# Token tiles of an audio tower: the routing weights' last five operations on POOL, and one-hot rows with the expert innermost in fp16

### What is the reference?

```python
scores = softmax(xf @ w_cls.T)                    # T x 64
_, topk_idx = top_k(scores + bias, 8)
w = take_along_axis(scores, topk_idx)
w = w / (w.sum(-1, keepdims=True) + 1e-20) * 1.5
routed = topk_idx < 32
w_r, w_z = where(routed, w, 0), where(routed, 0, w)
...                                               # slot of each token in its expert's list of 256
routed_out = einsum('tk,tkh->th', w_r, y_exp)
out = routed_out * (1.0 + w_z.sum(-1, keepdims=True))
```

### Which lines change?

In the tile steps, the sum of the chosen weights, its inverse, the two factors and the scaled row (five operations on VectorE) are made on POOL: the first two behind POOL's work for x, the other three ahead of its work for h. The inverse becomes a power of -1. The one-hot rows of the high digit are laid out with the expert innermost, as those of the low digit are. The rows of the table so come in another order, and the constants that pick from it are made for that order; same_half now also selects the expert. Behind the tiles, the partial sums are fp16 and the row of ones and zeros that widens them is stored in full width, in fp16. Set-up has three more operations on VectorE.

```diff
-        iota_hi1 = sb("iota_hi1", [P, GROUPS, EG, HI], F16)
+        iota_hi1 = sb("iota_hi1", [P, GROUPS, HI, EG], F16)
...
-        hot_hi = [sb(f"hot_hi{u}", [P, GROUPS, EG, HI], F16) for u in range(2)]
+        hot_hi = [sb(f"hot_hi{u}", [P, GROUPS, HI, EG], F16) for u in range(2)]
...
-        tbl_part = sb("tbl_part", [P, GROUPS, LO])
+        tbl_part = sb("tbl_part", [P, GROUPS, LO], F16)
...
-        same_hi, same_half = sb("same_hi", [P, HI8]), sb("same_half", [P, EG, HALVES], F16)
+        same_hi, same_half = sb("same_hi", [P, HI8, LO], F16), sb("same_half", [P, EG, HALVES], F16)
...
-            def weigh_rows(t):
+            def invert_weights(t):
 
                 if not has(t):
                     return
-                links = Links(pool, weight_links, (t.n - (TILES - 2)) * 4)
-                pool.wait_ge(route_links, t.n * 11 + 7 - (4 if final(t) else 0))
+                links = Links(pool, weight_links, t.n * 4)
+                pool.wait_ge(route_links, t.n * 7 + 7)
                 stand(pool)
                 links.chain(pool.tensor_scalar(wsum[0:R, :], wreal[0:R, :], wzero[0:R, :], 1e-20, ALU.add, ALU.add))
                 links.chain(pool.tensor_tensor(winv[0:R, :], wsum[0:R, :], minus_one[0:R, :], ALU.pow))
+
+            def weigh_rows(t):
+
+                if not has(t):
+                    return
+                links = Links(pool, weight_links, t.n * 4 + 2)
                 stand(pool)
                 links.chain(pool.tensor_scalar(wzn[0:R, :], wzero[0:R, :], winv[0:R, :], SCALE, ALU.mult, ALU.mult))
...
                 if not draining(s):
                     move_numbers(s + -4)
+                    invert_weights(s + -3)
                 rstd(s, t_links, var_t_ready, mv_t[:, 1:2], 1e-6, ve_t, rs_t, rs_t_ready)
...
                 rstd(s + -2, o_links, var_o_ready, mv_o[:, 1:2], 1e-5, ve_o, rs_o[s.slot(2)], rs_o_ready, mv_o[:, 0:1], nm_o, xf_ready)
+                if not draining(s):
+                    weigh_rows(s + -3)
                 rstd(s, h_links, var_h_ready, mv_h[:, 1:2], 1e-5, ve_h, rs_h, rs_h_ready, mv_h[:, 0:1], nm_h, hx_ready, rs1_h)
                 if draining(s):
                     move_numbers(s + -4)
-                if draining(s) and s.off > TILES:
+                    invert_weights(s + -3)
                     weigh_rows(s + -3)
...
                 def hot_high(self):
-                    self.hot(hot_hi, iota_hi1, hi1, 3, [R, GROUPS, EG, HI]).then_inc(hot_ready, 1)
-
-            def weigh_rows(route):
-
-                route.total()
-                route.invert_total()
-                route.zero_weight()
-                route.factor()
-                route.write()
+                    self.hot(hot_hi, iota_hi1, hi1, [R, GROUPS, HI, EG]).then_inc(hot_ready, 1)
...
-                links.chain(dve.tensor_scalar(same_hi[:, :], hi_at[:, :], part_hi_f[:, :], None, ALU.is_equal))
+                links.chain(dve.tensor_scalar(same_hi[:, :, :], hi_at[:, :, :], part_hi_f[:, :], None, ALU.is_equal))
                 links.chain(dve.tensor_scalar(same_half[:, :, :], half_at[:, :, :], part_half_f[:, :], None, ALU.is_equal))
+                links.chain(dve.tensor_tensor(same_half[:, :, :], same_half[:, :, :],
+                                              same_expert[:, :].unsqueeze(2).to_broadcast([P, EG, HALVES]), ALU.mult))
...
-            links.chain(dve.tensor_reduce(tbl_part[:, :, :], tmp_tbl.rearrange("p (g l e) -> p g l e", g=GROUPS, e=EG), AX.X, ALU.add))
+            links.chain(dve.tensor_reduce(tbl_part[:, :, :], tmp_tbl.rearrange("p (g l e) -> p g l e", g=GROUPS, e=EG), AX.X, ALU.max))
             wide = [P, GROUPS, HI8, LO]
             dve.tensor_tensor(tbl_wide[:, :, :, :], tbl_part[:, :, :].unsqueeze(2).to_broadcast(wide),
-                              same_hi[:, :].unsqueeze(1).unsqueeze(3).to_broadcast(wide), ALU.mult).then_inc(tbl_ready, 1)
+                              same_hi[:, :, :].unsqueeze(1).to_broadcast(wide), ALU.mult).then_inc(tbl_ready, 1)
```

More of the change, by code:

```diff
@@ L219, in audio_tower @@
         tbl_wide = sb("tbl_wide", [P, GROUPS, HI8, LO], F16)
-        part_i, part_hi, part_half = sb("part_i", [P, 1], I32), sb("part_hi", [P, 1], I32), sb("part_half", [P, 1], I32)
+        part_i, part_row = sb("part_i", [P, 1], I32), sb("part_row", [P, 1], I32)
+        part_hi, part_half = sb("part_hi", [P, 1], I32), sb("part_half", [P, 1], I32)
         part_hi_f, part_half_f = sb("part_hi_f", [P, 1]), sb("part_half_f", [P, 1])
-        hi_at, half_at = sb("hi_at", [P, HI8]), sb("half_at", [P, EG, HALVES])
-        same_hi, same_half = sb("same_hi", [P, HI8]), sb("same_half", [P, EG, HALVES], F16)
+        hi_at, half_at, expert_at = sb("hi_at", [P, HI8, LO], F16), sb("half_at", [P, EG, HALVES]), sb("expert_at", [P, EG])
+        same_hi, same_half = sb("same_hi", [P, HI8, LO], F16), sb("same_half", [P, EG, HALVES], F16)
         slot_row = sb("slot_row", [P, E * HALVES], U32)
@@ L519, in _ @@
             pool.iota(iota_lo[:, :, :, :], pattern=[[0, GROUPS], [1, LO], [0, EG]], base=0, channel_multiplier=0, **fits).then_inc(made, 1)
-            pool.iota(iota_hi1[:, :, :, :], pattern=[[0, GROUPS], [0, EG], [1, HI]], base=1, channel_multiplier=0, **fits).then_inc(made, 1)
+            pool.iota(iota_hi1[:, :, :, :], pattern=[[0, GROUPS], [1, HI], [0, EG]], base=1, channel_multiplier=0, **fits).then_inc(made, 1)
             pool.iota(rank_at[:, :], pattern=[[1, E]], base=0, channel_multiplier=0, **fits).then_inc(made, 1)
@@ L524, in _ @@
             pool.iota(spare_row[:, :], pattern=[[1, 1]], base=T + 1, channel_multiplier=1, **fits).then_inc(made, 1)
-            pool.iota(same_i[:, :], pattern=[[-HI, EG]], base=0, channel_multiplier=1).then_inc(made, 1)
+            pool.iota(same_i[:, :], pattern=[[0, EG]], base=0, channel_multiplier=1).then_inc(made, 1)
             pool.wait_ge(made, 13)
@@ L531, in _ @@
             pool.iota(part_i[:, :], pattern=[[0, 1]], base=0, channel_multiplier=1).then_inc(made, 1)
-            pool.iota(hi_at[:, :], pattern=[[1, HI8]], base=0, channel_multiplier=0, **fits).then_inc(made, 1)
-            pool.iota(half_at[:, :, :], pattern=[[HALVES, EG], [1, HALVES]], base=0, channel_multiplier=0, **fits).then_inc(made, 1)
+            pool.iota(hi_at[:, :, :], pattern=[[1, HI8], [0, LO]], base=0, channel_multiplier=0, **fits).then_inc(made, 1)
+            pool.iota(half_at[:, :, :], pattern=[[0, EG], [1, HALVES]], base=0, channel_multiplier=0, **fits).then_inc(made, 1)
+            pool.iota(expert_at[:, :], pattern=[[1, EG]], base=0, channel_multiplier=0, **fits).then_inc(made, 1)
             for u in range(2):
                 pool.memset(xn[u][:, D - 1:D], 1.0).then_inc(made, 1)
-            pool.wait_ge(made, 20)
+            pool.wait_ge(made, 21)
             pool.iota(over_list[:, 0:1], pattern=[[0, 1]], base=E - 1, channel_multiplier=0)
@@ L570, in rstd @@
                         links(pool.tensor_scalar(one_more[0:R, :], rs[0:R, :], 1.0, None, ALU.add))
+            def invert_weights(t):
[3 more added lines that the diff above has]
+                pool.wait_ge(route_links, t.n * 7 + 7)
+                stand(pool)
+                links.chain(pool.tensor_scalar(wsum[0:R, :], wreal[0:R, :], wzero[0:R, :], 1e-20, ALU.add, ALU.add))
+                links.chain(pool.tensor_tensor(winv[0:R, :], wsum[0:R, :], minus_one[0:R, :], ALU.pow))
             def weigh_rows(t):
@@ L575, in weigh_rows @@
                     return
-                links = Links(pool, weight_links, (t.n - (TILES - 2)) * 4)
-                pool.wait_ge(route_links, t.n * 11 + 7 - (4 if final(t) else 0))
-                stand(pool)
-                links.chain(pool.tensor_scalar(wsum[0:R, :], wreal[0:R, :], wzero[0:R, :], 1e-20, ALU.add, ALU.add))
-                links.chain(pool.tensor_tensor(winv[0:R, :], wsum[0:R, :], minus_one[0:R, :], ALU.pow))
+                links = Links(pool, weight_links, t.n * 4 + 2)
                 stand(pool)
@@ L612, in _ @@
             pool.tensor_scalar(s_t1, s_sin, 0.0, None, ALU.mult).then_inc(made, 1)
-            chain(pool.tensor_scalar(s_cos, s_cos, 0.0, None, ALU.mult), 22)
+            chain(pool.tensor_scalar(s_cos, s_cos, 0.0, None, ALU.mult), 23)
             pool.tensor_tensor(s_t2, s_cos, s_t1, ALU.subtract).then_inc(made, 1)
-            chain(pool.tensor_tensor(s_sin, s_cos, s_t1, ALU.add), 24)
+            chain(pool.tensor_tensor(s_sin, s_cos, s_t1, ALU.add), 25)
             pool.tensor_tensor(s_t2, s_t2, s_cr, ALU.mult).then_inc(made, 1)
-            chain(pool.tensor_tensor(s_sin, s_sin, s_ci, ALU.mult), 26)
+            chain(pool.tensor_tensor(s_sin, s_sin, s_ci, ALU.mult), 27)
             pool.tensor_tensor(s_t2, s_t2, s_sin, ALU.subtract).then_inc(made, 1)
@@ L1072, in __init__ @@
                 def __init__(self, t):
-                    self.t, self.u, self.links = t, t.slot(2), Links(dve, route_links, t.n * 11 - (4 if final(t) else 0))
```

(30 more changed lines are left out.)

### What did one profiled run look like?

How to read it: one execution, slowest core, us unless ns; L and a number is a source line. 1 busy time by engine, 2 the same in 40 slices (tenths; PEclk the granted TensorE clock), 3 DMA queues, 4 the chain that set the end, 5 groups by cost and what they waited for, 6 DMA issues and landing times.

```text
span 436.1 us, 7924 instructions
## 1 busy us (share of the span) xinstructions
PE 368.0 (84%) x1837; PEld 298.9 (69%) x1837; DVE 365.1 (84%) x791; ACT 283.7 (65%) x452; POOL 184.1 (42%) x306
## 2 busy tenths in 40 slices
PE   3899899999999999673399999999999999998000
PEld 3687787877777777452278888888888888887000
DVE  2899998999999988877579999999999999996032
ACT  3636246656556455353379999999999999995000
POOL 5322245433543533325545555446544567423200
PEclk9999999999999999966589999999999999999755
DMA  8992977466232101111269999999999999983598
GB/s 274 322 247 82 327 217 232 173 182 190 66 100 74 42 34 51 50 50 39 54 202 330 363 355 387 343 347 396 358 331 403 397 311 384 376 284 50 112 423 346
DMA packets 30555, 101.45 MB, mean 233 GB/s; under 512 B 6731, under 2 KB 7371, under 8 KB 25776
## 3 DMA queue, kind: packets, MB, share of 16 engines
q1 hardware_dynamic: 23552, 90.68, 56.8%
q0 software_dynamic: 6240, 10.10, 11.7%
q10 hardware_dynamic: 720, 0.21, 0.2%
HBM read 88.40 MB, written 18.28 MB: 245 GB/s over the span
## 4 chain that ended last, share of the span: by engine, by line
PE 46%; DVE 24%; issue 12%; DMA 7%; POOL 3%; SPq 3%; ACT 1%; DVEq 1%; POOLq 0%; ACTq 0%
PE bank L1727 24%; PE bank L1751 12%; PE bank L1711 4%; DMA ring<-odd_sums 3%; DMA xt<-in_x_dram 2%; PE bank L1736 2%; DVE h L1023 2%; DVE hc L1017 2%; PE bank L1563 1%; PE bank L1541 1%; DVE attn L1045 1%; DVE st_h L1028 1%; DVE w_lo L1300 1%; DVE small L1394 1%; POOL rs_a L562 1%
## 5 line engine op out<-in xcount | busy, mean ns | idle before, releaser
L1440 DVE TENSOR_TENSOR w_lo<-ring,w_hi 128x1024 fp32r<-128x1024 f32 x38 | 46.2, 1217 | 2.7 <-DMA small<-token_rows,slot_row 2.7
L1445 DVE TENSOR_TENSOR w_lo<-ring,w_hi 128x1024 fp32r<-128x1024 f32 x37 | 45.0, 1215 | 0.0
L1440 DVE TENSOR_TENSOR m_all<-ring,m_all 128x1024 fp32r<-128x1024 f32 x36 | 43.8, 1216 | 0.0
L1727 PE MATMUL bank<-m_all,late 128*128 128x512 f32 x144 | 41.4, 407 | 0.3 <-ACT m_all L884 0.2
L884 ACT CAST w_hi<-ring 128x1024 fp32r<-128x1024 f32 x38 | 40.1, 1057 | 0.0
L890 ACT CAST w_hi<-ring 128x1024 fp32r<-128x1024 f32 x37 | 39.4, 1064 | 0.0
L884 ACT CAST m_all<-ring 128x1024 fp32r<-128x1024 f32 x36 | 38.1, 1057 | 0.2 <-issue 0.2
L629 POOL DMA_INDIRECT small<-token_rows,slot_row x24 | 26.7, 1114 | 10.7 <-issue 10.7
L1727 PEld LDWEIGHTS bank<-m_all,late 128*128 128x128 f32 x144 | 25.8, 190 | 6.1 <-ACT m_all L884 1.1
L1563 PE MATMUL bank<-m_all,late 128*128 128x512 f32 x96 | 27.1, 427 | 0.7 <-ACT late L727 0.7
L1751 PE MATMUL bank<-w_hi,late 128*128 128x512 f32 x74 | 26.2, 435 | 1.1 <-ACT late L902 1.1
(11 more groups left out here) (269 smaller groups left out, 1047.8 us busy)
## 6 DMA issues: line engine op xcount, KB each, us to landing
ring<-in_L_ffn_w_gate_up_dram SPq DMA_DIRECT2D x37, 1024.0 KB, 7.9
ring<-in_L_ffn_w_down_dram SPq DMA_DIRECT2D x37, 512.0 KB, 9.4
xt<-in_x_dram SPq DMA_DIRECT2D x53, 64.0 KB
sums<-h SPq DMA_DIRECT2D x12, 256.0 KB, 2.2
odd_sums<-h SPq DMA_DIRECT2D x12, 256.0 KB, 3.2
token_rows<-xf SPq DMA_DIRECT2D x11, 272.0 KB, 2.3
ring<-sums SPq DMA_DIRECT2D x4, 736.0 KB, 8.3
ring<-odd_sums SPq DMA_DIRECT2D x4, 736.0 KB, 9.5
```

Source lines behind the costliest of these rows:

```text
L1440: dve.tensor_tensor(wgu_lo[u][:, half, :], wgu[w][:, half, :], wgu_hi[u][:, half, :], ALU.subtract).then_inc(wgu_lo_ready, 1)
L1445: dve.tensor_tensor(wdn_lo[u], wdn[w], wdn_hi[u], ALU.subtract).then_inc(wdn_lo_ready, 1)
L1727: last = pe.matmul(p_gu[u][:, :], (xeT_lo if part == 1 else xeT)[u][:, k, :], (wgu_lo if part == 2 else wgu_hi)[u][:, k, :], start=(part = ...
```

### How fast was the old version?

| What | Value |
| --- | --- |
| span | 436.1 us |
| TensorE busy | 368.0 us (84%) |
| VectorE busy | 365.1 us (84%) |
| ScalarE busy | 283.7 us (65%) |
| POOL busy | 184.1 us (42%) |
| tiles and drain end (slot_row made) | about 210 us |
| VectorE busy in 132.60 to 145.20 us | 11.60 us of 12.60 |
| POOL busy in 132.60 to 145.20 us | 5.76 us of 12.60 |

### What happened to the run time?

Change in run time: -1.4%.

The changed kernel takes 431.44 us (median of six runs, 430.97 to 432.09) against 438.01 us of the kernel before in the same series. The ratio is 0.9857, with a 95% interval of 0.9843 to 0.987: 6.3 us or 1.4% less, 5.7 to 6.9 us. The profiled execution took 431.84 us with a span of 430.1 us (before 436.1).

What follows compares the result with a forecast made beforehand. Two close limits were seen in the token steps, VectorE's queue with POOL and a nearly full TensorE, whose idle time caps the gain. Steps 2.7 us plus drain 0.5 less set-up 0.2 make 3.0 us: 435.4 us, range 433.2 to 437.6.

Steps and rivals of the forecast that it cites:

- TensorE's idle time as a cap: Token steps: TensorE lets only its idle time be taken, 0.38 us times nine is 3.4 us, counted as 2.7.
- The offer: Token steps: VectorE and POOL together offer about 0.6 to 0.85 us per step.
- the first steps would give less: First of the nine steps: they leave TensorE less idle time, so 2.7 us is counted, not 3.4.
- The five operations: VectorE between rs_a and h: one holds the queue for 0.13 us, so moving five gives about 0.6 us per step.
- The one-hot rows: High digit's rows in the steps: 663 ns falls to 410 ns; POOL's ve_h beside them may end up to 0.25 us sooner.
- POOL has the time: POOL's waits for VectorE in a step: the five moved operations, some 0.3 to 0.6 us each, are expected to fit.
- The way to the other side: Steps: POOL ends the weights late, rs_h and rs_a come 1 us later against 0.75 saved, about 440.7 us; slower 0.07.
- The drain: Behind the tiles: gains about 0.5 us, 0.25 each from one faster one-hot operation and a faster widening of the table.
- The set-up: Three more small operations and a wider one: at most 0.6 us, largely hidden behind TensorE, counted as 0.2 us.
- the expert stage moved forward whole: Expert stage: it moves forward whole, with the 3.0 us sum gained ahead of it.

### Why was the prediction right or wrong?

The direction was right and the time was not: 435.4 us with a range down to 433.2 was forecast, and 431.44 us came.

**The main cause.** A token step was set by one loop through VectorE and POOL: from attn (VectorE's operation that takes the inverse root rs_a) through VectorE's queue to the variance of h, then through POOL's two inverse roots to rs_a, which releases the next attn. The change shortened both parts of it. From attn to the variance the kernel before took 9.6 to 9.7 us and the changed one 8.9 to 9.0 in the middle steps; from there to the end of rs_a 2.94 became 2.72 us in most of them. Nine steps went from 112.84 to 105.31 us, 7.53 us less. With the five operations of the weights moved and the old one-hot rows, the nine steps took 107.16 us, and the kernel ran in 433.97 us; the first part of the loop was 8.9 to 9.0 us, the second still 2.94 to 2.96 us in most steps. So the move gave 5.68 us of the 7.53 and the rows the other 1.85. The new rows without the move were not run.

**The step that failed: TensorE's idle time as a cap.** The prediction took what VectorE and POOL offered, 0.6 to 0.85 us per step, and let only 0.38 us of it through, since the windows showed TensorE busy for all but that; it counted 2.7 us for the nine steps, and they gave 7.53. The offer itself, taken nine times, is 5.4 to 7.7 us and holds what came. TensorE's idle time was counted too small. A row of matmuls stands as busy for 0.16 to 0.23 us behind the point where the next could start: in one step the starts give 0.86 us of standing still at two places and 0.24 us at a third, where the window showed 0.53. The proof that the room was there is that three more matmuls, 0.70 us of work, went into each of eight steps of the kernel before: its nine steps took 112.92 us instead of 112.84, and it ran in 438.47 us against 438.44. The Trainium skill, Perfetto Trace Analysis, section "Identifying the Most-Contended Engine", states that matmul busy time is no good measure of how close a kernel is to roofline, because pipelined instructions look smaller in the trace. The first half agrees with this case: TensorE was busy for 12.07 and 12.37 of 12.60 us, and 0.70 us of work found room. The reason goes the other way here, as the rows ahead of a wait look larger, by 0.16 to 0.23 us.

**TensorE is not the limit after the change either, but close.** Its rows are full (11.77 of 11.77 us). Yet with two matmuls per tile left out of the changed kernel the step stayed at 11.77 us, and with 0.7 us of matmuls added it grew by 0.56 us. So some 0.15 us is free in a middle step. Only the first of the nine steps looks held by TensorE: it went from 12.66 to 12.23 us, TensorE is busy in all of it, and VectorE waits 0.5 us in it for ScalarE's copy of a transpose, which it does in no middle step. That the first steps would give less was forecast; it was true of one.

**The five operations.** They were priced at 0.13 us each, about 0.6 us in sum, from the distance between the start of one and the next. They gave 0.7 us (9.6 to 9.7 down to 8.9 to 9.0), by two errors that nearly cancel. By their starts the five hold VectorE for 0.13, 0.06, 0.10, 0.12 and 0.14 us, 0.55 in sum. And the first, the sum of the weights, seems to wait for its operand: from the start of the operation that makes it to that of the first one behind the sum, it was 0.42 us before (139.86 to 140.28) and is 0.18 us after (148.25 to 148.43), 0.24 us for an operation that was priced at 0.13.

**The one-hot rows.** That shorter one-hot rows of the high digit (hot_hi) would let POOL's first operation on the variance of h (ve_h) end up to 0.25 us sooner was right: it went from 0.46 to 0.24 us, and with the old layout and the moved weights it stayed at 0.46. hot_hi itself stands ahead of VectorE's wait for rs_a, so its own 0.27 us only makes that wait longer: in most middle steps VectorE waited 0.45 us before and 0.52 us after, with rs_a 0.22 us sooner. The Trainium skill, SBUF — State Buffer, section "Who interferes with whom", states that a VectorE instruction with two SBUF inputs contends with a GpSimd instruction that reads SBUF. The trace agrees: ve_h takes 0.46 us beside the long hot_hi and 0.24 us beside the short one, and another POOL operation of one column takes 0.77 us (nm_x, of the norm of x) beside VectorE's addition of attn and hx, where its like in the norm of h takes 0.27.

**POOL has the time.** Right. With the weights, POOL's busy time in a step rose from about 5.7 to 8.1 us, and its work for h still starts 0.20 us behind the variance of h, as before. The way to the other side, in which the weights make rs_a later by 1 us in each step, so did not come; its price was 440.7 us, where nine times 0.25 us on 438.36 is 440.6. The margin is small: the weights end at 142.76 and the work for h starts at 142.97. The operations were put at 0.3 to 0.6 us each, and one of them, the second factor, takes 0.84 us in a step and 0.27 us in the first drain step; it did no harm.

**The drain.** Predicted to gain 0.5 us by the faster one-hot rows and the faster widening of the table, it lost 0.1 us. The widening fell from 0.69 to 0.42 us and the one-hot rows by as much as in the steps, but in the first drain step POOL now makes the weights, which VectorE made before while it waited for TensorE. ScalarE ended the mean square of the next tile at 186.97 us, and POOL took it up only at 188.12, behind the five operations of the weights; before it took it up 0.19 us after ScalarE's end (194.21, 194.40). Hence attn waits for rs_a for 1.05 us. From ScalarE's end to attn it is 2.06 us and was 1.18 (to 195.39), 0.88 us more, which takes up what the faster operations give. This is read from the trace alone; no run put the drain's weights back on VectorE.

**The set-up.** Counted at 0.2 us, it cost 0.39 us by the rows: the stretch of small constants took 1.69 us and takes 2.08. It is not hidden: VectorE's next operations follow it without a gap. The routed steps started 0.84 us later, but 0.45 us of that was there ahead of the stretch (59.50 and 59.95 us). Single executions differ by about as much here: with one and the same new set-up the stretch starts at 59.62 us where two matmuls per tile are left out of later steps, and the first attn comes at 64.57 and 64.90 us.

The sum by the two profiles is 0.84 - 7.53 + 0.11 = -6.58 us at slot_row (the last result of the drain), and 0.58 us more in the expert stage. The runs of the kernel before differ by more than that (436.81 to 440.29 us), but the traces all lean one way: from slot_row to the end it is 226.07 us in the kernel before and 225.96 with matmuls added to it, and 226.65 to 227.30 in the four kernels that came to slot_row sooner. So it is open whether the expert stage moved forward whole, as the prediction had it.

### What carries over to other kernels?

Before an engine is taken as a cap, read its queue by the starts of its instructions and not by its busy time: for a matmul group compare the distance to the next start with that of the same group where nothing waits. Where the next instruction always stands behind a small chain on another engine, look for the loop that closes through both and price an edit by its place in it, in the same step before and after: five tiny operations inside gave 0.7 us a step, and a large one outside gave only what it held up on POOL. Work that fits into POOL's waits in the steady steps may be in the way in the drain, where the order of the waits is another.

### What did the runs show that I had not expected?

- TensorE's busy time in the same work is not fixed: 12.07 and 12.37 us in stretches of 12.60, 11.75 in a step of 11.75, and 11.74 of 11.77 with two matmuls fewer. A wait of about 0.17 us behind a group of large matmuls, and of 0.24 us behind the transposes of h, leaves no gap in its rows at all.
- The two limits lay within about 0.15 us of each other after the change, which no busy share showed; only adding and taking away work did.
